# Moving the first transposes of h one quarter earlier inside layer 3's projection

### Which function is being tuned?

```python
def gat_layer(x, mask, W, a_src, a_dst, bias, concat):
    xl = (x @ W).reshape(B, N, H, F)
    asrc = jnp.einsum('bnhf,hf->bnh', xl, a_src)
    adst = jnp.einsum('bnhf,hf->bnh', xl, a_dst)
    e = jax.nn.leaky_relu(asrc[:, :, None, :] + adst[:, None, :, :], NEG_SLOPE)
    e = jnp.where(mask[..., None], e, NEG_INF)
    attn = jax.nn.softmax(e, axis=1)
    out = jnp.einsum('bsdh,bshf->bdhf', attn, xl)
...
h = jax.nn.elu(gat_layer(x, mask, W1, att_src1, att_dst1, b1, concat=True))
h = gat_layer(h, mask, W2, att_src2, att_dst2, b2, concat=False)
x = _layernorm(x + h)
...
Wh = jnp.matmul(x, W)
e = jnp.where(adj > 0, _leaky(s_i[:, :, None] + s_j[:, None, :]), -9e15)
h_prime = jnp.einsum('bij,bjf->bif', jax.nn.softmax(e, axis=1), Wh)
x = _layernorm(x + _leaky(h_prime))
```

### What does the change do?

The four transposes of h's first half stand after the second quarter of layer 3's projection and not after the third. The order on the other engines and all buffers are as they were.

```diff
                 xw1(i, r, [3])
                 av3(i - 4)
                 av1(i - 1)
-                xw3(i - 3, [0, 1, 2])
+                xw3(i - 3, [0, 1])
                 ht(i - 1, 0)
-                xw3(i - 3, [3])
+                xw3(i - 3, [2, 3])
                 pt2(i - 2)
                 ht(i - 1, 1)
                 hw2(i - 1, [0, 1])
```

### What did one profiled run look like?

One profiled execution on the slowest core, in us unless ns is written; L12 is line 12 of the kernel. 1 busy time (PEld: TensorE's weight loads), 2 busy tenths in 40 slices (PEclk: granted clock), 3 DMA queues, 4 the chain that ended last, 5 costly groups with the idle time before them and its releaser, 6 DMA issues.

```text
span 2592.8 us, 58516 instructions
## 1 busy us (share of the span) xinstructions
PE 2494.8 (96%) x18304; PEld 2422.7 (93%) x18304; DVE 1786.8 (69%) x4737; ACT 1853.1 (71%) x4750; POOL 1328.7 (51%) x1289
## 2 busy tenths in 40 slices
PE   5999999999999999999999999999999999999995
PEld 4999999999999999999999999999999999999994
DVE  7666667677676666666676666767767666666663
ACT  3677777777777777777777777777777777777773
POOL 3455555555555555555555555555555555555541
PEclk8999999999999999999999999999999999999997
DMA  4221222222222222222222222222222212212210
GB/s 162 56 67 60 69 62 66 62 67 68 60 68 68 60 69 68 60 69 67 60 70 66 61 69 63 64 66 64 67 61 67 68 60 68 68 60 70 67 50 26
DMA packets 138691, 171.71 MB, mean 66 GB/s; under 512 B 20752, under 2 KB 69904, under 8 KB 138384
## 3 DMA queue, kind: packets, MB, share of 16 engines
q1 hardware_dynamic: 138384, 167.97, 21.1%
HBM read 133.96 MB, written 33.95 MB: 65 GB/s over the span
## 4 chain that ended last, share of the span: by engine, by line
PE 42%; issue 29%; POOL 19%; ACT 5%; DVE 4%; DMA 1%; POOLq 0%; SPq 0%; DVEq 0%; ACTq 0%
PE wide L339 18%; PE pair L339 14%; POOL xl_lo L1015 6%; POOL p_n L954 3%; POOL x_b L967 2%; PE heads L405 2%; POOL y L1000 2%; PE pair L448 2%; POOL mask L988 2%; DVE ht_lo L795 2%; PE score L448 2%; ACT ht_hi L587 1%; ACT lr L653 1%; POOL z L961 1%; POOL mask L992 1%
## 5 line engine op out<-in xcount | busy, mean ns | idle before, releaser
L339 PE MATMUL pair<-w_hi,ht_hi 128*128 128x258 f32 x2048 | 422.6, 288 | 31.1 <-DVE ht_lo L795 31.1
L339 PE MATMUL pair<-w_lo,ht_hi 128*128 128x258 f32 x2048 | 414.9, 284 | 0.0
L339 PE MATMUL pair<-w_hi,ht_lo 128*128 128x258 f32 x2048 | 414.4, 283 | 0.0
L339 PEld LDWEIGHTS pair<-w_hi,ht_hi 128*128 128x128 f32 x2048 | 325.3, 190 | 69.3 <-issue 57.9
L1015 POOL TENSOR_TENSOR xl_lo<-xl,xl_hi 128x1024 fp32r<-128x1024 f32 x128 | 305.3, 2385 | 162.7 <-ACT xl_hi L548 162.7
L339 PE MATMUL wide<-w_hi,xt_hi 128*128 128x344 f32 x1536 | 349.8, 335 | 20.3 <-DVE w_lo L724 11.2
L339 PE MATMUL wide<-w_lo,xt_hi 128*128 128x344 f32 x1536 | 329.6, 323 | 0.0
L339 PE MATMUL wide<-w_hi,xt_lo 128*128 128x344 f32 x1536 | 327.0, 321 | 0.0
L339 PEld LDWEIGHTS pair<-w_hi,ht_lo 128*128 128x128 f32 x2048 | 319.9, 191 | 0.0
L339 PEld LDWEIGHTS pair<-w_lo,ht_hi 128*128 128x128 f32 x2048 | 317.8, 190 | 0.0
L795 DVE SCALAR_TENSOR_TENSOR ht_lo<-heads,ht_hi 128x512 fp32r<-128x512 f32 x256 | 177.1, 692 | 173.3 <-ACT ht_hi L587 173.1
(11 more groups left out here) (113 smaller groups left out, 6384.2 us busy)
## 6 DMA issues: line engine op xcount, KB each, us to landing
xt<-in_x_t SPq DMA_DIRECT2D x128, 256.0 KB, 3.2
rows<-att_d SPq DMA_DIRECT2D x128, 256.0 KB, 3.4
x_in<-in_x SPq DMA_DIRECT2D x128, 256.0 KB, 3.6
out<-res SPq DMA_DIRECT2D x128, 256.0 KB, 2.7
rows<-att_d SPq DMA_DIRECT2D x256, 64.0 KB, 3.1
adj<-in_adj_t SPq DMA_DIRECT2D x128, 64.0 KB, 3.1
att_d<-att1t SPq DMA_DIRECT2D x512, 0.5 KB
w_raw<-in_w SPq DMA_DIRECT2D x9, 512.0 KB, 4.0
```

Of the source, the lines that this page charges most:

```text
L339: mm = pe.matmul(d, lhs[a], rhs[b](ch), start=(k == 0 and n == 0), stop=(k == kts - 1 and n == 2), skip_group_check=True)
```

### What were the times without the change?

| what | value |
|---|---|
| median time of 3 runs | 2593.71 us (2593.12 to 2594.06) |
| profiled execution, its own time | 2594.58 us |
| profiled execution, span | 2592.8 us |
| TensorE matmuls busy | 2494.8 us (96%) |
| ScalarE busy | 1853.1 us (71%) |
| VectorE busy | 1786.8 us (69%) |
| GpSimd busy | 1328.7 us (51%) |
| TensorE idle in front of `hw2`, ended by `ht_lo` | 31.1 us in 128 waits, longest 0.9 us |

### Did it help?

Run time went down by 2.2%.

| | before | after |
|---|---|---|
| median time, 6 runs each | 2593.89 us (2593.03 to 2594.37) | 2536.89 us (2535.40 to 2539.72) |
| span of the profiled execution | 2592.8 us | 2535.2 us |
| granted TensorE clock | 0.987 | 0.987 |

The ratio after to before is 0.9782, 95% interval 0.977 to 0.9795: the kernel is 57.0 us faster, which is 0.45 us in each of about 127 steps. The number of instructions is the same (58516).

A forecast was written before the change was run, and what follows sets the result against it. The prediction took TensorE as the bound where the change acts: of a 0.47 us stop a step (60 us), 0.1 us was kept back, leaving 0.38 us in 127 steps, 48 us, for 2545 us; range 2530 to 2577 us.

The forecast's parts named there:

- The size of the stop: In front of layer 2's projection: TensorE could start at 1307.13 but started at 1307.60, a loss of 0.47 us a step.
- The move of ht_hi and ht_lo: First transposes start 0.73 us earlier, ht_hi comes 0.55 to 0.65 us earlier, and ht_lo ends near 1306.85, before TensorE needs it.
- The room at the other end: First half of h on VectorE: ready near 1304.1, so the transposes moved to 1304.76 should not wait.
- The way to a slower kernel: Moved transposes wait 0.6 us for late h; less the 0.47 us, this costs 0.13 us a step: 2610 us, slower 0.03.
- What was kept back: ScalarE and VectorE, partly hung on GpSimd and DMA chains, come later in the shorter step; 0.1 us of wait may remain.
- the 60 us bound: Whole stop in front of layer 2's projection: 0.47 us a step in about 127 steps makes 60 us.
- What bounds the kernel now: The kernel is bound by TensorE where the change acts, stopping in nearly every step in front of layer 2's projection.

### Why was the prediction right?

The main cause: before the change TensorE stopped in each step in front of layer 2's projection until VectorE had made the low half of the transposed h. The stops took 57.9 us in 128 steps, read from the idle time of the weight loads, and the change left 2.2 us of them. The time fell by 57.0 us, from 2593.89 to 2536.89 us. That it is this stop, and not the new order of TensorE's work, is shown from two sides. With the old order kept, and only the wait for the low half put in front of the matmuls that read it, the kernel took 2533.26 us. With the new order kept and ScalarE made 0.5 us later at the transposed h, it took 2570.39 us, and 38.4 us of the stop were back.

- **The size of the stop.** The prediction took 0.47 us of a step from the distance between the starts of the second transposes and the projection, and not the 0.24 us that the list of idle times gives (31.1 us in 128 waits). This was the step that mattered: it gave a bound of 60 us where the idle list would have given 31. Over all steps the distance (median) fell from 0.83 to 0.35 us, which is the whole of the forecast stop, and the step became 0.45 us shorter. The Trainium skill, page "Perfetto Trace Analysis", section "Tensor Engine Instruction (MATMUL, LD_WEIGHTS)", says that the end of a TensorE record is worked out from the instruction's size and a delay of SBUF, and not observed. The trace agrees: with the same 18304 matmuls their busy time fell by 27.3 us together with the stops.

- **The move of ht_hi and ht_lo.** Forecast was that the transposes start 0.73 us earlier, that ScalarE, busy until then, lets `ht_hi` follow 0.55 to 0.65 us earlier, and that `ht_lo` is ready before TensorE needs it. Counted from the start of layer 3's output product in each step, the transposes stand 0.73 us earlier (4.33 before, 3.60 us after) and `ht_hi` 0.65 us (4.97 and 4.32 us). ScalarE is what lets it go: `ht_hi` starts 0.64 us after the transposes before and 0.72 us after them now, as soon as ScalarE is done with the work in front. `ht_lo` is handed over 0.18 us before it is needed. The steps are counted from these two records, before and after:

```profile
1301.16 0.39 PE L448 MATMUL pair<-wh_hi,p_hi 128*128 128x512 f32 x1
```

```profile
1273.30 0.39 PE L448 MATMUL pair<-wh_hi,p_hi 128*128 128x512 f32 x1
```

- **The room at the other end.** Forecast was that the moved transposes would not wait for h, which was to be ready about 0.65 us before them. It is ready 0.57 us before them. The forecast took 0.9 us for VectorE's statistics between the halves of h, which is the sum of two records (0.69 and 0.18 us) that overlap their neighbours; the trace of before has the end of the first half at 1304.19 and not near 1304.1:

```profile
1303.50 0.69 DVE L787 SCALAR_TENSOR_TENSOR h<-ex,heads 128x512 f32<-128x512 f32 x1 [0.54 <-ACT ex L580]
```

The way to a slower kernel that the prediction named, a wait of the transposes for h with ready work behind them, exists, but it begins one quarter further on: with the transposes moved by one more quarter that wait took 35.1 us in 126 steps, and the kernel took 2567.30 us, still less than before.

- **What was kept back.** The prediction kept back about 0.1 us of a step, in case chains through GpSimd and the DMA hold ScalarE and VectorE back in the shorter step; this made 2545 us of a full gain of about 2534 us. This term was too large, and it is why 2545 us was forecast and 2536.89 us measured. Counted from the start of layer 3's output product, VectorE starts the first half of h after 2.34 us in both kernels, and ScalarE is done with the work in front of `ht_hi` after 4.42 us before and 4.41 us after: neither came later in the shorter step, and next to nothing of the stop remained (2.2 us in 2 waits). Of the 60 us bound 57 us came. With the old order and the wait moved, 59 us came (2592.54 to 2533.26 us), so most of the rest is a price of the new order, of which the last section tells, and not a remainder of the stop.

- **What bounds the kernel now.** The prediction held that TensorE bounds the kernel where the change acts. The Trainium skill, page "Perfetto Trace Analysis", section "Identifying the Most-Contended Engine", advises to judge TensorE by the share of its peak that the matmuls reach and by the busy share of its weight loads, and not by the busy share of its matmuls. The trace agrees in that the two busy shares differ: the matmuls' share went only from 96% to 97%, while that of the weight loads went from 93% to 96% with their busy time unchanged (2422.7 and 2422.2 us). The chain that ended last is a weaker sign. Its TensorE part went from 42% to 95% of the span with the change, but it is 52% in the kernel with the old order and the moved wait, which is as fast (2533.26 us).

### What carries over to other kernels?

When a pipelined engine hands a result to others and needs it back, measure the round trip against the ready work that stands between, from start to start; then move the first hand-over forward by one block at a time until the producer's end is met. Here, with two quarters of layer 3's projection between the first transposes of h and layer 2's projection, the kernel took 2536.89 us; one quarter was 0.45 us a step too little (2593.89 us), and with three the transposes ran into the making of h and the step lost 0.24 us (2567.30 us). Also see which operand the first instructions after a wait really read: putting the wait for the low half in front of its first reader, four matmuls later, gave the same gain with no move at all (2533.26 us).

### What did the runs show of the hardware?

The idle list of the matmuls can hide half of a stop or nearly all of it. A stop of 0.47 us showed as 0.24 us before the change. In the kernel with the new order and one more ScalarE copy in front of `ht_hi`, a stop of 0.31 us showed in 5 steps of 128, as 3.4 us of 38.4. The idle time of the weight loads in front of the same matmuls had nearly the full size each time (0.45 and 0.30 us a step), though under "issue", without a releaser.

Free of the stop, the old order was 3.8 us faster than the new one (2533.26 and 2537.07 us), with the same matmuls and the same late wait. The clock is not the cause. These lines show TensorE from 500 to 2000 us in the old order and in the new one (busy us, matmuls begun, granted clock, DMA share, GB/s): the clock is the same, and the new order gets through 18 matmuls fewer.

```profile
500.00:2000.00 1500.00, 1499.47 (x11249) 1.00 0.21 67
```

```profile
500.00:2000.00 1500.00, 1499.65 (x11231) 1.00 0.22 67
```

The difference stands in every step, which takes 19.05 us in the old order and 19.08 us in the new one (medians). From start to start nearly all of these 0.03 us lies in the matmuls of layer 1's projection (5.84 and 5.86 us a step), some 9 us after the transposes that moved, and not where the order differs. Why the same matmuls take longer there is open.
